# One scan per unit, kept states added to the drive, and a re-placed FFN sum in a fused Mamba and mixture-of-experts kernel

## The diff under test

Three things. (1) The sum of the first sequence's FFN, its transpose and its store move to units 39 to 42, and GpSimd's `x1b` of the second sequence to unit 43. (2) TensorE gets matmuls of zeros ("hot", 128x128, nothing added to the result) in unit 57 and around the last transpose, and loses the twelve of unit 14; ScalarE's Gelu visit for sequence 2 goes from unit 57 to 56. (3) In the last sequence a unit is one scan of 1024 elements, where its two decay rows lie side by side in the ring (units 52, 57 and 62 keep two scans of 512). The decay is 0 at the first token of each state's stretch: dt is set to 1e32 there before the Exp. The state at token 255 is multiplied by the decay of token 256 when kept, and GpSimd adds it to the drive's first column.

```diff
 EARLY "PE":
-           10: [("hot", 8)], ..., 14: [("hot", 12)]},
+           10: [("hot", 8)], ..., 13: [("z0", 1), ("z1", 1)],
+           39: [("fo0", 0), ("fo1", 0), ("fo2", 0)], 41: [("bt", 0)]},
     "ACT":
+           40: [("fo", 0)]
-    "POOL": {2: [("wdt1", 0)]}, "SP": {},
+    "POOL": {2: [("wdt1", 0)], 43: [("x1b", 1)]}, "SP": {42: [("store", 0)]},
 FFN "PE":
-    15: ["fo0"], 16: ["fo1", "fo2"]
+    16: ["fo0", "fo1", "fo2"]
 TAIL "PE":
-    9: [("wo", 3)]
+    9: [("hot", 8), ("wo", 3)]
 TAIL "ACT":
-    9: [("eu", 2)]
+    8: [("eu", 2)]
 LAST "PE":
-    ("fo2", 3), ("tr2", 4), ("sh", 4)
+    ("fo2", 3), ("hot", 5), ("tr2", 4), ("hot", 4), ("sh", 4)
...
 # ScalarE, softplus of dt; cuts = 2 in the last sequence
+                if cuts:
+                    out, src = (v.rearrange("p (s t) -> p s t", s=cuts) for v in (out, src))
+                    fn(dt_at[:, hf, 0:cuts], src[:, :, 0], ACT.Softplus, bias=dtb_col[:, hf:hf + 1])
+                    fn(out[:, :, 0], reset[:, 0:cuts], ACT.Identity)
+                    out, src = out[:, :, 1:], src[:, :, 1:]
...
 # ScalarE, decay rows of the last sequence
-                if skip:
-                    fn(both_states[:, :, 0], zeros[:, 0:2], ACT.Identity)
...
-                    act.wait_ge(scan_ok, 2 * g + 2)
-                    fn(h_end[:, hf, n0:n0 + states], by_state(h_sb, states)[:, :, T // 2 - 1], ACT.Identity)
+                            fn(decay_at[:, hf, :], a_neg[:, hf, :], ACT.Exp, scale=dt_at[:, hf, 1:2])
...
 # GpSimd, a unit's drive; t0 > 0 in units 56 to 63
+                if t0:
+                    link(ins)
+                    at = by_state(drive[:, g % DRIVES], states)[:, :, 0]
+                    ins = tt(out=at, in0=at, in1=h_end[:, hf, n0:n0 + states], op=ALU.add)
...
 # GpSimd, its own units of the first half
+                    tt(out=h_end[:, hf, n0:n0 + states], in0=by_state(h_sb, states)[:, :, T // 2 - 1],
+                       in1=decay_at[:, hf, n0:n0 + states], op=ALU.mult)
...
 # VectorE
-                        for i in range(2):
-                            ins = v.tensor_tensor_scan(hs_row[k][:, at], kept(r)[:, at], drive[:, g % DRIVES, k, at],
-                                                       h_end[:, hf, n:n + 1], ALU.mult, ALU.add)
+                    if merged(g) and together:
+                        dve.wait_ge(decay_ok, 2 * g + 2)
+                        src = decay[:, at:at + 2].rearrange("p k t -> p (k t)")
+                        v.tensor_tensor_scan(..., src, drive[:, g % DRIVES]..., 0.0, ALU.mult, ALU.add)
+                    else: two scans of 512, as in the other sequences
-                            ins = v.tensor_copy(h_end[...], hs_row[k]...[:, :, T // 2 - 1])
+                            ins = v.tensor_tensor(out=h_end[:, hf, ns], in0=hs_row[k]...[:, :, T // 2 - 1],
+                                                  in1=decay_at[:, hf, ns], op=ALU.mult)
```

## What the kernel has to compute

```python
x = x + mamba(layernorm(x))      # layernorm again inside, projections, conv, then:
    h   = exp(dt * A) * h + (dt * u) * B      # per token, for 256 x 16 states
    y   = sum over the states of h * C
    out = ((y + u * D_param) * silu(z)) @ W_out
x = x + ffn(layernorm(x))        # (shared SwiGLU expert + 2 of 8 Gelu experts / 2) / 2
```

## Baseline

| stretch, us | TensorE busy | VectorE busy | ScalarE busy | GpSimd busy | granted TensorE clock |
|---|---|---|---|---|---|
| 110 to 145 | 33.51 | 33.35 | 31.39 | 32.83 | 0.95 |
| 145 to 180 | 30.30 | 31.90 | 26.49 | 30.14 | 1.00 |
| 210 to 225 | 11.93 | 14.90 | 13.49 | 13.96 | 0.89 |
| 225 to 240 | 11.94 | 13.37 | 11.72 | 14.03 | 0.89 |
| 240 to 255 | 13.46 | 12.89 | 11.50 | 8.49 | 1.00 |
| 262 to 270 | 6.74 | 1.95 | 2.89 | 1.62 | 0.79 |
| 270 to 278.5 | 4.61 | 1.14 | 2.14 | 0.00 | 0.87 |
| whole span, 278.5 | 249.30 | 243.04 | 203.62 | 222.41 | |

### One profiled run, no edit

The page is one execution under the profiler, slowest core; times in us unless marked ns, Lnnn a source line. Parts: engine busy times, 40 slices in busy tenths (PEclk is TensorE's granted clock), DMA queues, the critical chain, the costliest instruction groups (busy, mean ns, idle before and its releaser), DMA issues.

```text
span 278.5 us, 3236 instructions
## 1 busy us (share of the span) xinstructions
PE 249.3 (90%) x914; PEld 147.6 (53%) x914; DVE 243.0 (87%) x348; ACT 203.6 (73%) x358; POOL 222.4 (80%) x138
## 2 busy tenths in 40 slices
PE   6896998999999995999999978799986895998984
PEld 5772443456644532435544533255874493777873
DVE  4879999999989899999899699999899998979511
ACT  2457778997885839998888179999948989577042
POOL 5373999999979899899999867999799999842110
PEclk9999999999999999799999999999999898899978
DMA  6748994268890000968910014788601000001001
GB/s 149 172 119 264 374 386 184 68 242 254 303 344 8 0 9 15 272 226 308 313 75 2 0 47 150 219 319 270 251 0 38 0 4 1 0 0 38 0 4 38
DMA packets 25376, 38.06 MB, mean 137 GB/s; under 512 B 1727, under 2 KB 8692, under 8 KB 25358
## 3 DMA queue, kind: packets, MB, share of 16 engines
q1 hardware_dynamic: 25104, 37.72, 41.6%
q0 software_dynamic: 96, 0.07, 0.2%
q10 hardware_dynamic: 158, 0.07, 0.1%
HBM read 36.54 MB, written 1.31 MB: 136 GB/s over the span
## 4 chain that ended last, share of the span: by engine, by line
PE 56%; DVE 16%; ACT 14%; issue 7%; POOL 5%; DMA 1%; SPq 0%; DVEq 0%; ACTq 0%
PE yacc L818 26%; PE bank L871 7%; DVE decay L1068 5%; ACT decay L572 3%; ACT decay L564 3%; POOL drive L459 2%; PE yacc L834 2%; DVE h_sb L1068 2%; PE bank L898 2%; PE bank L984 2%; DVE h_sb L1073 2%; PE bank L925 2%; PE bank L878 2%; PE yacc L812 2%; ACT he L769 2%
## 5 line engine op out<-in xcount | busy, mean ns | idle before, releaser
L459 POOL TENSOR_TENSOR drive<-wdt,bcbc 128x1024 f32<-128x1024 f32 x63 | 147.6, 2371 | 12.5 <-DVE decay L1068 5.9
L1068 DVE TENSOR_TENSOR_SCAN decay<-decay,drive 128x512 f32<-128x512 f32 x82 | 95.9, 1213 | 1.4 <-ACT decay L564 1.1
L818 PE MATMUL yacc<-hc,ident 128*128 128x512 f32 (+1 forms) x240 | 92.8, 518 | 3.9 <-DVE hc L1107 1.8
L564 ACT ACTIVATE decay<-dt,a_neg 128x512 f32<-128x512 f32 x96 | 61.9, 680 | 16.9 <-DVE hc L1102 8.4
L818 PEld LDWEIGHTS yacc<-hc,ident 128*128 128x128 f32 x240 | 45.3, 195 | 40.7 <-issue 31.5
L1102 DVE TENSOR_TENSOR hc<-decay,bcbc 128x1024 f32<-128x1024 f32 x37 | 45.3, 1224 | 1.1
L472 POOL TENSOR_TENSOR hcp<-h_sb,bcbc 128x1024 f32<-128x1024 f32 x16 | 37.9, 2368 | 8.3 <-DVE h_sb L1068 4.0
L1068 DVE TENSOR_TENSOR_SCAN h_sb<-decay,drive 128x512 f32<-128x512 f32 x28 | 32.6, 1206 | 0.0
L572 ACT ACTIVATE decay<-dt,a_neg 128x255 f32<-128x255 f32 (+1 forms) x64 | 27.0, 460 | 6.0 <-DVE hc L1102 4.2
L818 PE MATMUL yacc<-hcp,ident 128*128 128x512 f32 (+1 forms) x80 | 30.1, 507 | 0.0
L549 ACT ACT_TABLE_LOAD x18 | 23.1, 1283 | 1.5
(11 more groups left out here) (154 smaller groups left out, 334.5 us busy)
## 6 DMA issues: line engine op xcount, KB each, us to landing
bcbc<-bc_scratch SPq DMA_DIRECT2D x64, 512.0 KB, 6.9
xin<-in_L_attn_x_dram SPq DMA_DIRECT2D x8, 128.0 KB, 3.6
w_e<-in_L_ffn_w_dram SPq DMA_DIRECT2D x2, 512.0 KB
out_dram<-res SPq DMA_DIRECT2D x6, 128.0 KB, 2.4
w_s<-in_L_ffn_sw_dram SPq DMA_DIRECT2D x3, 128.0 KB
w_in<-in_L_attn_W_in_dram SPq DMA_DIRECT2D x1, 256.0 KB, 3.9
bc_scratch<-small SPq DMA_DIRECT2D x4, 64.0 KB, 1.6
out_dram<-res SPq DMA_DIRECT2D x3, 64.0 KB, 2.1
```

Of the source, the lines that this page charges most:

```text
L459: nc.gpsimd.tensor_tensor(out=by_state(drive[:, g % DRIVES], states), in0=wdt[:, b % 2, hf, t0:t0 + size].unsqueeze(1).broadcast_to([128, ...
L564: fn(kept(r), dt[:, b % 2, hf, :], ACT.Exp, scale=a_neg[:, hf, n:n + 1]).then_inc(decay_ok, 1)
L818: ins = mm(y, ident[:, :], by_state(product(g), states)[:, i], start=(first and i == 0), stop=(last and i == states - 1))
L1068: v.tensor_tensor_scan(hs_row[k], kept(r), drive[:, g % DRIVES, k], 0.0, ALU.mult, ALU.add).then_inc(scan_ok, 1)
```

## Expected

The prediction took no single engine to bound the kernel, with the chain of waits changing between VectorE, GpSimd and TensorE. It summed 280.5 - 5 (last sequence) - 1.5 (middle) - 1 (end) = 273.0 us, range 269.5 to 277.5.

## Measured

Run time went down by 3.1%.

The changed kernel takes 271.18 us, median of four runs (270.88 to 271.63), against 280.36 us for the kernel before in the same comparison: ratio 0.969, 95% interval 0.9633 to 0.9748. The profiled execution took 271.63 us, its span is 269.8 us, 8.7 us shorter than the 278.5 us of before. Where a kernel has runs more than 1.5% above its fastest, the times and ratios given here leave those runs out.

What follows compares the result with a forecast made beforehand.

Steps and rivals of the forecast that it cites:

- the last sequence: Last sequence: VectorE loses 7.5 us of scans, TensorE's bank wait and slow matmuls are attacked; 5 us taken as real.
- the moved FFN sum: Middle: the first sequence's FFN sum, 3.5 us of matmuls, moves to where TensorE has slack; 1.5 us gained.
- the end: Four matmuls near the end take twice their time elsewhere; if the clock holds 1.8 us come back, 1 counted.
- The scans: Last sequence, VectorE: fewer, longer scans save 1.8 us in the first half, 4.7 and 1.0 in the second; 7.5 us.
- GpSimd or TensorE as the next limit: Last sequence: GpSimd gains 3 us of work against 2.2 idle and does not eat the gain; TensorE may.
- GpSimd's adds: Last sequence: small adds and products near 0.2 us each, 3 us in all; last drive ends near 246.6, not 245.9 us.
- The Gelu visit and the bank: Last sequence: TensorE waits for the second Gelu visit, then four matmuls take 3.52 instead of 1.72 us; earlier visit attacks this.
- The zero products as a means to hold the clock: At the end, nine zero products of about 0.11 us fit into gaps of 0.7 and 0.6 us; the clock may hold.
- The way to the other side: Second half: GpSimd and ScalarE become the pace, moved sum holds its PSUM bank: 284 us; slower by over 1%: 0.04.

## Afterwards

### Why the prediction was right, and which of its terms were wrong

The time, 271.18 us, lies in the predicted 269.5 to 277.5 and 1.8 us below the predicted 273.0. The sum gave the last sequence (shorter scans, earlier Gelu visit, zero products) 5 us, the moved FFN sum 1.5 us and the end 1 us. Read from VectorE's lead in the two profiled executions, these parts come out near their sizes: 4.8, 1.2 and 1.3 us. The rest of the 8.7 us between the two executions is a term put at nothing, the twelve zero products taken out of unit 14, with 1.6 us, and 0.4 us between units 43 and 49, less 0.6 us by which the changed kernel's execution was behind at unit 16. The shares inside the 5 us, and the reason for the 1.5 us, were wrong, as told below.

**Main cause.** The order of work of TensorE and ScalarE. With the orders alone, and the old scans, the kernel took 272.02 us; with the new scans alone, and the old orders, 281.98 us (before: 280.77 us in both comparisons). No single move makes the gain. Read from one profiled execution each of the kernel before and of the orders alone, of the 8.9 us between them, the earlier Gelu visit and the zero products of unit 57 give 2.9 us, the zero products gone from unit 14 give 1.6, the moved sum of the first sequence 1.4, the first part of the second sequence's sum, one unit later, 1.0, and the end, from the last gating product on, 1.3.

**The moved sum was put at 1.5 us, "since VectorE idles little there".** The size holds, the reason does not. Between 122 and 157 us TensorE works without a gap and VectorE comes to fetch its results. It waited 0.84 us at the gating product of unit 32 and 2.47 us at the output projection of unit 37; after the move neither wait is there. But a wait of 1.99 us comes at unit 40, behind the sum's new place, so of 3.3 us of waits 1.2 to 1.4 us last to unit 43. VectorE's busy share did not show this: 33.35 in 35 us from 110 to 145 us, where the first wait stands, and 31.90 in 35 us from 145 to 180 us, where the second does. With this sum put back, and with it the twelve zero products of unit 14 and the first part of the second sequence's sum, the changed kernel took 277.12 us, 5.9 us more. The three were not tried apart. In the profiled executions only 1.2 of the 7.1 us between them arise around the moved sum and 1.6 at the zero products; the largest other parts stand behind two groups of four matmuls at half speed, 3.68 us after a gap of 2.65 and 3.55 us after a gap of 2.0. Whether the moved sum has a part in those is not shown.

**The zero products of unit 14 were put at nothing.** They took 2.7 us of TensorE, and VectorE waited behind them, 0.83 us at unit 16 and 0.68 us at unit 21. Both waits are gone. The lead of 1.6 us appears in all three pairs of traces in which they are the difference.

**The scans were put at 7.5 us of VectorE's time.** By the spans in the traces they give 3.2 us. The sum multiplied mean durations: 4 x 0.737 and 2 x 1.213 us. Instructions of one engine overlap in the trace. VectorE's timeline before has the four scans of a unit as one row:

```profile
223.42 2.67 DVE L1073 TENSOR_TENSOR_SCAN decay<-decay,h_end,drive 128x256 f32<-128x256 f32 x4
```

2.67 us from first start to last end, not 2.95; two scans of 512 take 2.33, not 2.43; and the joint one 2.29, not 2.17. So a unit gives 0.38 us in the second half and 0.04 in the first: 6 x 0.38 + 2 x 0.34 + 7 x 0.04 = 3.2 us. The page says the same in its busy column, which is a union: 16.0 us for 24 scans is 0.67 each. VectorE's busy total fell by 3.0 us, from 243.0 to 240.0. The size agrees with what the per-element cost leaves to save: from 512 to 1024 elements a scan grows from 1.21 to 2.29 us, 2.1 ns per element, which joining does not touch. The Trainium skill, in "DVE: opcode table, instruction layouts, handler registers and perf-mode slots", section 6, "Datapath and trigger behaviour", says that the built-in scan runs at half throughput because its feedback costs bubble cycles per element; the trace agrees: a scan of 1024 elements takes 2.29 us where the product of 1024 elements takes 1.22.

**Of these 3.2 us little reaches the end.** The prediction feared GpSimd or TensorE as the next limit. Between units 49 and 63 the new scans gain 1.2 us, both with the old orders and with the new ones: time won in a scan is waited away at the next visit, as at unit 56's gating product, where VectorE waits 0.79 us for TensorE, and 0.45 us with the new orders and old scans. And the new scans cost time ahead of that, a term that the prediction left out. On ScalarE setting dt at the first tokens and taking the decay of token 256 add 0.96 us (3.87 instead of 2.91 us), and TensorE's wait for a bank behind it grows by 0.94 us, from 1.71 to 2.65 us with the old orders and from 1.12 to 2.06 us with the new ones. With the orders in place the scans are worth 0.8 us by the medians (272.02 against 271.18), not told from nothing. GpSimd's adds were sized well: 0.20 us each, and its last drive is finished 0.8 us earlier than before, where 0.7 us later was forecast.

**The Gelu visit and the bank: right in kind.** In the kernel before TensorE waited 3.00 us for a bank that this visit frees, then ran four matmuls at half speed. With the visit put back alone, and the zero products kept, the kernel took 273.0 us, 1.8 us more. That the last sequence comes to 4.8 us where 5 were counted is in part luck: the 5 rested on 7.5 us of scans, which gave 1.2, beside these two costs of TensorE.

**The zero products as a means to hold the clock: wrong.** They were taken at 0.11 us each and as the means to hold the clock. A product of 128x128 in fp32 is two rows of 0.11 us, so eight take 1.78 us and the five before the last transpose 1.17 us, in a gap of 0.7: the transpose starts about 0.5 us after its operand is ready. And the clock is held without them. Without the eight of unit 57 the kernel took 271.65 us and the four matmuls behind still ran at full speed; without the nine at the end it took 270.38 us, and the matmuls behind took 1.1 us for four, where the kernel before had 1.87. The end did become shorter, by 1.3 us from the last gating product on (18.15 to 16.85 us), and 1 was forecast; but not through these products. What held the clock there is not shown; the run without them shows only that they are not needed.

**The way to the other side** (joint waits pace the unit, the moved sum holds its bank, 284 us) did not happen: with the orders alone TensorE's wait of 2.56 us at 162 us, for a bank that VectorE's residual visit frees, is gone, since that visit moved along with the sum. In the changed kernel VectorE waited 0.36 us for decays and 0.41 us for a drive, once each, in the last sequence. ScalarE was not 90% busy there before either, but 36.7 of 45 us, 82%.

Left open: the change also lets TensorE add unit 61's products before unit 62's. It stands in every run with the new orders, and was not tried alone. Nor were the zero products of unit 14 and the two moved sums.

### What to carry to other kernels

Look at each place where one engine fetches another's result, and add up the waits there; a busy share of 91% hid a wait of 2.5 us. Then follow the lead, unit by unit, to where it lasts: of 3.3 us of waits that the re-placed block removed, 2.0 us came back behind its new place. When a change puts several moves back at once, read which units each of them can touch before one is called the cause. For joined or split instructions read the span of the whole group in the timeline, or busy divided by count, never count times the mean duration. Before zero products are put in to hold a clock, find the wait in front of the slow matmuls: take it away and they are not needed. On an engine that others wait for they cost time: the twelve in unit 14 cost 1.6 us.

### What the runs showed of the hardware that was not expected

TensorE's granted clock after an idle time of the same length came out differently in different executions: after 2.56 us of idle at 162 us four matmuls of 512 columns took 1.98 us in the kernel before and 3.64 us in the one with the scans alone, whose code up to there differs little. After 2.0 us of idle in front of the same four matmuls near 220 us they took 3.55 us with the first sequence's sum put back, and 1.98 us with the Gelu visit put back and without the zero products of unit 57. The Trainium skill, in "TensorE: Matmul & The Clock Gate", section "What's actually happening", gives the two levels as 2.4 and 1.2 GHz; the four matmuls of 1.72 and 3.52 us agree with that factor. A profile of one execution can so show, or hide, 1.7 us in one stretch. In the changed kernel's runs the two with a mean granted clock of 0.97 took 271.47 and 271.63 us, and the two at 0.993 and 0.994 took 270.89 and 270.88.
